# Layer 3 of a four-layer graph network: six GpSimd tiles split into two products, two more tiles on GpSimd, and a reordered head

## The chip, the cores and the metric

The kernel runs on the 8 cores of one Trainium2 chip. Each core computes one of the 8 batch entries and no core talks to another. The metric is the device time of the slowest core in microseconds (us), the median of several runs; lower is better.

## What is computed

The reference sends x, of shape 8 x 1024 x 128, through four graph layers, each with a layer norm and a ReLU ahead of it and a residual sum behind it. The change touches the fourth, layer 3, alone. It is a graph attention with 8 heads of 16 features whose scores are a sum of a source term and a destination term, under a leaky ReLU, and whose weights are masked and scaled by the adjacency matrix:

```python
h = jnp.maximum(_layernorm(x, axis=-1), 0.0)
x_proj = jnp.einsum('bnd,hdf->bhnf', h, W)
e_src = jnp.einsum('bhnf,hf->bhn', x_proj, a_src)
e_dst = jnp.einsum('bhnf,hf->bhn', x_proj, a_dst)
e = jax.nn.leaky_relu(e_src[..., :, None] + e_dst[..., None, :], 0.2)
e = e + (beta * jnp.log(prior + 1e-6))[:, None, :, :]      # prior is adj
e = jnp.where(adj > 0, e, neg_inf)
attn = jax.nn.softmax(e, axis=-1)
out = einsum('bhij,bhjf->bhif', attn, x_proj) ... @ W_out.T
```

## The kernel before, in words

**The factoring.** The exponential of the leaky ReLU of a sum is the larger of two products, each of a factor of the row i and a factor of the column j. Divided by what depends on i alone, the weight of edge (j, i) in head h becomes `edge[j, i] * max(r[i], c[j])`. Here `edge` holds the powers of the adjacency (zero where there is no edge), r is the row factor of the head, the same in all 128 partitions and 1024 elements long, and c is one number for each partition (`c3`). What is left of the column, `d3`, is multiplied into the values V: `v3` holds, for each block of 128 nodes and each head, 16 features, a column of `d3` for the sum of the weights, and zeros up to 32.

**Tiles and chunks.** A tile is the weights of one head for one block c of 128 nodes j (partitions) and all 1024 nodes i. There are 8 heads and 8 blocks, so 64 tiles. They are worked off in 16 chunks n of four tiles: n = 0 to 7 are the blocks of heads 0 to 3 (group 0), n = 8 to 15 those of heads 4 to 7 (group 1). In a chunk, k = 0 to 3 is the head in the group.

**Who makes a tile.** VectorE makes one in a single instruction (L1576): the maximum of the row factor in PSUM `slot[k]` with `c3`, times `edge`. A tile of GpSimd's takes two instructions of ScalarE and one of GpSimd, since GpSimd does not read PSUM: ScalarE writes `relu(r - c)` (L1121, with the negated c, `nc3`, as its bias) and adds c in a second pass (L1122); GpSimd multiplies by `edge` (L508). `by_gpsimd(n)` (L71) says which tiles are GpSimd's: k = 3 of every chunk, and k = 2 too in the chunks of `SHARED` (L64), 20 in all. VectorE makes the other 44. `POOL_ORDER` and `VECTOR_ORDER` (L78 to L84) are the two orders, written out by hand: VectorE's begins (0,2), (1,2), (0,0), (0,1), (1,0), (1,1), then goes by chunks, and by k over the last two chunks of each group.

**Buffers.** VectorE's tiles go round 12 buffers (`ring3`, L262) and GpSimd's round 8 (`pool_ring3`). A tile waits for the product of the chunk that used its buffer last (`pv3_done`): the 13th tile of VectorE for chunk 0, the 14th for chunk 1.

**TensorE.** For each chunk, and in each of the two halves of 512 columns, it adds four products of `v3` (128 x 32, one for each head) with the tiles into `acc` (L902). Head k of the group lands in the partitions 32k to 32k+31 of `acc`, so the four products use the four column groups of the array. A chunk is started when all its tiles are there. Ahead of the first chunk of each group one product with a single row goes over the whole of `acc` (L895). The row factors are spread over the partitions by TensorE (`row_factors`, L856): heads 2 and 3 first, into slot 2 and `acc`, then, when V is scaled and slots 0 and 1 are free, heads 0 and 1, then head 7 into `acc`. ScalarE keeps copies of the factors of 3, 7, 2 and 6 in SBUF for GpSimd's tiles (`keep_factors`, L1105). Ahead of chunk 5 (`REFILL`) TensorE waits for VectorE's last tile of each slot in group 0, (7,0), (7,1) and (7,2), and spreads heads 4, 5 and 6. ScalarE copies `acc` out after chunk 7 (L1132), with its tile of chunk 9 issued ahead of it. Ahead of chunk 13 (`G0_DONE`) TensorE transposes the sums of group 0, and VectorE normalises them behind its tile (15,1).

**The head.** TensorE makes, piece by piece of the transposed activations (`PIECES3`), the destination terms in all partitions (`d3(k)`, from which VectorE takes the maximum, L1508, `dmax3`), the source terms (`s3(k)`) and V with c's exponent (`v3_rows`, L818). VectorE subtracts the maximum from the source terms (`shift`, L1514), ScalarE takes their exponential into `tB` (L1097), of which the row factors are spread. From the last columns of V come `dm3` (L1534), then `c3` and `d3` (L1100, L1101), `nc3` (L1543), and `v3` (L1547, L1549). Lines that the steps touch:

```python
row_factors((2, 3), (slots[2], accs))       # L871
pe.wait_ge(S["v3_ready"], 1)
row_factors((0, 1), slots)                  # L873
pe.wait_ge(S["fac3_ready"], 1)
row_factors((7,), (accs,))                  # L875
```

Of the kernel before, what the change touches and what calls it, by code (L numbers as in the profile page):

```python
# [12 lines left out]
ALU = mybir.AluOpType  # L13
# [9 lines left out]
P = 128  # L23
# [40 lines left out]
SHARED = (3, 5, 9, 12)  # L64
# [22 lines left out]
def tiles_until(order, n):  # L87
# [55 lines left out]
    "p3_ready t3_ready p3_pool pv3_done o3_ready on3_psum on3_read cn3_ready cT3_psum cT3_ready o3_psum x_done")  # L143
# [29 lines left out]
def build(nc, a, out):  # L173
    with ExitStack() as ctx:
# [51 lines left out]

        bnst = sb("bnst", [P, T, 6])
# [100 lines left out]
        def tile3(n, k):  # L328

            if k in by_gpsimd(n):  # L330
                return pool_ring3[POOL_ORDER.index((n, k)) % len(pool_ring3)]
            return ring3[VECTOR_ORDER.index((n, k)) % len(ring3)]

# [178 lines left out]
        def _(pe):  # L512
# [287 lines left out]
            def layer3():  # L800
# [33 lines left out]
                s3(0)  # L834
# [6 lines left out]
                s3(1)  # L841
                s3(2)
                v3_rows(range(4, 6))
                pe.wait_ge(S["dmax3_ready"], 1)
                mm(acc[:, 0, 0:H3], ones[:], diag3[:], start=True, stop=True).then_inc(S["dmaxb3_psum"], 1)
                v3_rows(range(6, 8)).then_inc(S["v3_psum"], 1)
# [29 lines left out]
                for n in range(CHUNKS3):  # L876
# [22 lines left out]
                    pe.wait_ge(S["p3_pool"], tiles_until(POOL_ORDER, n))  # L899
                    for i in range(NH):  # L900
                        for h in range(4):
                            last = mm(sums3[32 * h:32 * h + 32, i * HALF:(i + 1) * HALF], v3[:, c, 4 * g + h, :],  # L902
                                      tile3(n, h)[:, i * HALF:(i + 1) * HALF],
                                      start=False, stop=(c == T - 1))
                        if n == CHUNKS3 - 1 and i == 0:
                            last.then_inc(S["pv3_done"], 1)
# [25 lines left out]
        def _(act):  # L932
# [151 lines left out]
            def layer3():  # L1084
# [9 lines left out]
                for i in range(2):  # L1094
                    cs = slice(i * HALF, (i + 1) * HALF)
                    act.wait_ge(S["s3_shifted"], i + 1)
                    go(tB[:, cs], tA[:, cs], ACT.Exp, scale=-(1 - ALPHA)).then_inc(S["r3_ready"], 1)  # L1097
                    if i == 0:
                        act.wait_ge(S["dm3_ready"], 1)
                        go(c3, dm3, ACT.Exp, scale=1 - ALPHA)  # L1100
                        go(d3, dm3, ACT.Exp, scale=ALPHA).then_inc(S["c3_ready"], 1)  # L1101
# [7 lines left out]
                keep_factors(3, accs)  # L1109
                for n in range(CHUNKS3):  # L1110
                    g, c = n // T, n % T
                    for k in by_gpsimd(n):
                        h = 4 * g + k
                        before = POOL_ORDER.index((n, k)) - len(pool_ring3)

                        if before >= 0:
                            act.wait_ge(S["pv3_done"], POOL_ORDER[before][0] + 1)

                        act.wait_ge(S["fac3_ready"], FACTORS_KEPT.index(h) + 1)
                        tile = tile3(n, k)  # L1120
                        link(go(tile, fac3[h], ACT.Relu, bias=nc3[:, c, h:h + 1]))  # L1121
                        go(tile, tile, ACT.Identity, bias=c3[:, c, h:h + 1]).then_inc(S["t3_ready"], 1)  # L1122
# [42 lines left out]
        def _(v):  # L1165
# [337 lines left out]
            def layer3():  # L1503
# [6 lines left out]
                def shift(i):  # L1510
# [18 lines left out]

                v.wait_ge(S["v3_psum"], 1)  # L1530
# [5 lines left out]

                shift(1)
# [6 lines left out]

                v.wait_ge(S["v3_zero"], 1)
                v.tensor_copy(v3[:, :, :, DH3], d3)  # L1547
                d3w = spread(d3.rearrange("p t h -> p (t h)"), DH3).rearrange("p (t h) f -> p t h f", h=H3)
                v.tensor_tensor(v3[:, :, :, 0:DH3], view[:, :, 0:P].rearrange("p t (h f) -> p t h f", h=H3), d3w,  # L1549
                                ALU.mult).then_inc(S["v3_ready"], 1)  # L1550
# [14 lines left out]
                for at, (n, k) in enumerate(VECTOR_ORDER):  # L1565
# [8 lines left out]
                    elif c == 0:  # L1574
                        v.wait_ge(S["r3_psum"], FACTORS_SPREAD.index(h) + 1)
                    v.scalar_tensor_tensor(out=tile3(n, k), in0=slot[k], scalar=c3[:, c, h:h + 1],  # L1576
                                           in1=edge[:, c, :], op0=ALU.max, op1=ALU.mult).then_inc(S["p3_ready"], 1)

# [66 lines left out]
```

## Time and profile before

| what | value |
|---|---|
| median of 3 runs | 295.33 us (295.06 to 295.95) |
| the profiled execution's own time | 295.45 us |
| its span on the slowest core, 5 | 293.3 us |
| spans of the 8 cores | 288.5 to 293.3 us |
| busy on core 5: TensorE, VectorE, ScalarE, GpSimd | 257.7, 239.4, 206.3, 184.8 us |
| mean granted TensorE clock of core 5 | 0.953 |

The span is the time from the first to the last instruction of the program on a core; the execution's own time, 295.45 us, is 2.15 us longer and is what the runs are measured by. Layer 3 takes about the last 77 us. In the profile PE is TensorE, DVE is VectorE, ACT is ScalarE and POOL is GpSimd, and Lnnn is a line of the kernel. One product of float32 stands as two matmul records, one for each of its two passes.

### The profile page before, as it was taken

What the parts mean: (1) busy time and instruction counts of PE and PEld (TensorE: products, weight loads), DVE (VectorE), ACT (ScalarE), POOL (GpSimd) and SP (SyncE); (2) the same over time, 40 slices, a digit from 0 to 9 for tenths busy, and PEclk for the clock granted to TensorE, in tenths of its full rate; (3) what the DMA queues carried; (4) which work ended last, traced back from release to release, by engine and by line L of the source; (5) the groups of instructions that cost most, each with busy time, mean ns of one, the idle gap of its engine ahead of it and who ended that gap; (6) DMA issues with size and microseconds to landing.
All of it is one profiled execution on the core that took longest, in us unless ns stands there. A gap on an engine that the chain in (4) does not pass through costs nothing.

```text
span 293.3 us, 5330 instructions; the slowest of 8 cores (288.5 to 293.3 us)
## 1 busy us (share of the span) xinstructions
PE 257.7 (88%) x2037; PEld 140.3 (48%) x2037; DVE 239.4 (82%) x439; ACT 206.3 (70%) x295; POOL 184.8 (63%) x130
## 2 busy tenths in 40 slices
PE   3989699999897889879699999999997498689885
PEld 3742122232143678856467777777764112113224
DVE  3397988889988498685899899999857998989953
ACT  1238757777769189855898878788734999679921
POOL 6563176774752500139969999999520689967950
PEclk9999979999997999999999999999999859787999
DMA  5998000000000020002430000000000000000001
GB/s 124 255 323 274 2 0 3 0 2 0 2 1 1 2 72 0 2 0 91 149 121 1 2 2 2 0 2 2 1 3 2 0 0 0 0 2 0 0 2 72
DMA packets 3912, 11.15 MB, mean 38 GB/s; under 512 B 688, under 2 KB 944, under 8 KB 3888
## 3 DMA queue, kind: packets, MB, share of 16 engines
q1 hardware_dynamic: 3600, 10.16, 11.1%
q10 hardware_dynamic: 288, 0.66, 0.8%
q8 instruction: 16, 0.26, 0.4%
q14 instruction: 8, 0.07, 0.1%
HBM read 10.29 MB, written 0.52 MB: 37 GB/s over the span
## 4 chain that ended last, share of the span: by engine, by line
PE 59%; DVE 19%; ACT 13%; issue 6%; POOL 2%; DVEq 0%; POOLq 0%; ACTq 0%
PE psum L522 11%; PE acc L902 8%; PE acc L753 6%; PE psum L731 6%; PE acc L641 5%; DVE ring L1576 3%; PE psum L617 3%; ACT ring L983 2%; PE psum L528 2%; PE acc L895 2%; ACT edge L1015 2%; ACT edge L1014 2%; PE psum L625 2%; DVE ring L1286 2%; DVE tiles L1576 1%
## 5 line engine op out<-in xcount | busy, mean ns | idle before, releaser
L508 POOL TENSOR_TENSOR tiles<-tiles,edge 128x1024 f32<-128x1024 f32 x20 | 46.8, 2370 | 18.3 <-ACT tiles L1122 18.3
L983 ACT ACTIVATE ring<-psum 128x1024 f32<-128x1024 f32 x32 | 31.1, 1021 | 18.7 <-PE psum L625 18.7
L1430 DVE CUSTOM_DVE_ANT_0 ring<-psum,maskB 128x1024 f32<-128x1024 f32 x32 | 38.8, 1217 | 0.0
L455 POOL TENSOR_TENSOR xs<-xs,tC 128x512 f32<-128x512 f32 x13 | 20.6, 1585 | 27.1 <-DVE tC L1299 27.1
L1055 ACT ACTIVATE ring<-ring,small 128x1024 f32<-128x1024 f32 x32 | 36.6, 1144 | 0.5 <-DVE small L1430 0.5
L902 PE MATMUL acc<-tiles,v 128*32 128x512 f32 x128 | 35.0, 692 | 1.1 <-POOL tiles L508 1.1
L522 PE MATMUL psum<-ident,ring 128*128 128x128 f32 x256 | 33.3, 273 | 0.0
L522 PEld LDWEIGHTS psum<-ident,ring 128*128 128x128 f32 x256 | 29.4, 140 | 5.2 <-issue 1.5
L469 POOL TENSOR_SCALAR maskB<-v 128x1024 bf16<-128x1024 int32 x8 | 28.9, 3636 | 4.3 <-issue 3.0
L1576 DVE SCALAR_TENSOR_TENSOR ring<-psum,vn,edge 128x1024 f32<-128x1024 f32 x24 | 29.1, 1276 | 2.9 <-issue 1.5
L902 PE MATMUL acc<-ring,v 128*32 128x512 f32 x96 | 28.1, 758 | 1.1 <-DVE hT L1576 1.1
L1289 DVE TENSOR_SCALAR ring<-ring 128x1024 f32<-128x1024 f32 x26 | 21.3, 824 | 6.6 <-ACT ring L983 6.2
L393 POOL TENSOR_SCALAR rstd<-mv 128x4 f32<-128x4 f32 (+2 forms) x11 | 2.6, 235 | 36.5 <-DVE mv L1188 30.9
L731 PE MATMUL psum<-stacks 128*128 128x512 f32 x64 | 22.8, 440 | 2.3 <-DVE small L1430 1.4
L1122 ACT ACTIVATE tiles<-tiles,vn 128x1024 f32<-128x1024 f32 x20 | 23.0, 1149 | 0.7
L641 PE MATMUL acc<-ring,ones 128*32 128x512 f32 x128 | 17.0, 605 | 3.5 <-DVE ring L1286 3.1
L617 PE MATMUL psum<-kq 32*128 32x512 f32 x128 | 19.2, 670 | 0.8 <-ACT ring L983 0.8
L753 PE MATMUL acc<-pair,vn 128*32 128x128 f32 x128 | 19.8, 278 | 0.0
L1121 ACT ACTIVATE tiles<-pair,vn 128x1024 f32<-128x1024 f32 x16 | 18.2, 1136 | 0.0
L641 PE MATMUL acc<-ring,vn 128*32 128x512 f32 x128 | 17.2, 609 | 1.0 <-DVE tC L1299 1.0
L440 POOL TENSOR_SCALAR pair<-maskB 128x512 f32<-128x512 bf16 x6 | 15.6, 2595 | 2.4 <-DVE maskB L1217 2.4
L483 POOL TENSOR_TENSOR edge<-edge,mask 128x1024 f32<-128x1024 f32 x8 | 17.0, 2144 | 0.0
(269 smaller groups left out, 684.4 us busy)
## 6 DMA issues: line engine op xcount, KB each, us to landing
edge<-in_adjT SPq DMA_DIRECT2D x8, 512.0 KB, 12.0
v<-in_adj SPq DMA_DIRECT2D x8, 512.0 KB, 3.3
rows<-in_rows ACTq DMA_DIRECT2D x1, 640.0 KB, 8.5
xin<-in_x SPq DMA_DIRECT2D x2, 256.0 KB, 3.6
out<-xs SPq DMA_DIRECT2D x2, 256.0 KB, 2.2
wT<-in_matrices SPq DMA_DIRECT2D x1, 320.0 KB, 13.1
wT<-in_matrices SPq DMA_DIRECT2D x1, 256.0 KB, 5.2
w<-in_L_gnn_W SPq DMA_DIRECT2D x2, 64.0 KB, 13.2
```

Source lines behind the costliest of these rows:

```text
L469: pool.tensor_scalar(maskB[:, c, :], adj_stage[:, c % 2, :].bitcast(I32), 0.0, -BIG, ALU.is_equal, ALU.mult).then_inc(S["maskN_ready"], 1)
L508: pool.tensor_tensor(tile, tile, edge[:, n % T, :], ALU.mult).then_inc(S["p3_pool"], 1)
L522: last = nc.tensor.transpose(dst[:, t * P:(t + 1) * P], src[:, t * P:(t + 1) * P], ident[:])
L617: last = mm(dst[h], k0T[hs, c * P:(c + 1) * P], q0T[hs, cols_q], start=True, stop=2 * n + h // 2 in CAPPED)
L641: last = mm(acc[h * DH0:(h + 1) * DH0, k, :], lhs, ring[:, (2 * m + h // 2) % RING, (h % 2) * HALF:(h % 2 + 1) * HALF], start=True, stop=True)
L731: last = mm(slot[1 - w % 2][:, cs], qs[:, h, blk * P:(blk + 1) * P], ks[:, h, cs], start=True, stop=True)
L753: last = mm(ctx2_at(blk)[h * DH0:(h + 1) * DH0], vn[:, c * P + h * DH0:c * P + (h + 1) * DH0], pT[(H0 * blk + h) % PT_RING][:, c * P:(c + ...
L902: last = mm(sums3[32 * h:32 * h + 32, i * HALF:(i + 1) * HALF], v3[:, c, 4 * g + h, :], tile3(n, h)[:, i * HALF:(i + 1) * HALF], start=Fal ...
L983: go(ring[:, u % RING, :], slot[slot0(u)], ACT.Exp, scale=SCALE).then_inc(S["e0_done"], 1)
L1055: go(ring[:, w % RING, :], ring[:, w % RING, :], ACT.Exp, scale=-1.0, bias=nm2[:, w:w + 1], accum_out=z2[:, w:w + 1]).then_inc(S["p2_ready ...
L1430: v.tensor_tensor_reduce(out=ring[:, w % RING, :], in0=slot[1 - w % 2], in1=maskB[:, w // H0, :], scale=-SCALE, scalar=-FLOOR, op0=ALU.add ...
L1576: v.scalar_tensor_tensor(out=tile3(n, k), in0=slot[k], scalar=c3[:, c, h:h + 1], in1=edge[:, c, :], op0=ALU.max, op1=ALU.mult).then_inc(S[ ...
```

## The change

Six of GpSimd's tiles are split (`SPLIT3`): (n, 3) for n = 0, 1, 2, 8, 9 and 10. Since `edge * max(r, c)` is `edge * relu(r - c) + c * edge`, ScalarE leaves the second pass over such a tile out and writes, instead, c times the values of the head (128 x 32, `v3_scaled`); TensorE adds the product of these with `edge` itself, in the same column group, ahead of the four of the chunk. `SHARED` has six chunks in place of four, so that GpSimd has 22 tiles and VectorE 42. Both orders follow from it by the same rules. In chunk 0 ScalarE makes the split tile directly from the factor in `acc` and keeps its copy behind it. In the head all three `s3` follow `d3(2)`, the rows of V of blocks 4 to 7 follow the sum of `dmax3`, `shift(1)` follows `shift(0)` directly, ScalarE takes both exponentials of the row before those of the column, and V is scaled (`values3`) behind VectorE's first tile rather than ahead of it.

```diff
...
 CHUNKS3 = H3 * T // 4
 REFILL = 3
-SHARED = (3, 5, 9, 12)
+SHARED = (2, 4, 6, 9, 11, 13)
+SPLIT3 = ((0, 3), (1, 3), (2, 3), (8, 3), (9, 3), (10, 3))
 G0_DONE = 13
 FACTORS_SPREAD = (2, 3, 0, 1, 7, 4, 5, 6)
 ROW_TILE = 32
...
     "r3_psum fac3_ready v3_ready "
-    "p3_ready t3_ready p3_pool pv3_done o3_ready on3_psum on3_read cn3_ready cT3_psum cT3_ready o3_psum x_done")
+    "p3_ready v3c_ready t3_ready p3_pool pv3_done o3_ready on3_psum on3_read cn3_ready cT3_psum cT3_ready o3_psum x_done")
 class Links:
...
         cn3 = hn[:]
         v3 = sb("v3", [P, T, H3, SLOT3])
+        v3_scaled = sb("v3_scaled", [P, len(SPLIT3), SLOT3])
         bnst = sb("bnst", [P, T, 6])
         mv = sb("mv", [P, T, 2])
         rstd, minus_half = (sb(n, [P, T]) for n in ("rstd", "minus_half"))
...
             if k in by_gpsimd(n):
                 return pool_ring3[POOL_ORDER.index((n, k)) % len(pool_ring3)]
             return ring3[VECTOR_ORDER.index((n, k)) % len(ring3)]
+
+        def v3c(n, k):
+
+            return v3_scaled[:, SPLIT3.index((n, k)), :]
         sums3 = acc[:].rearrange("p i c -> p (i c)")
...
                 pe.wait_ge(S["o2_read"], T)
                 d3(0)
                 piece_transposed(1)
-                s3(0)
                 v3_rows(range(0, 2))
                 d3(1)
                 piece_transposed(2)
                 v3_rows(range(2, 4))
                 pe.wait_ge(S["empty_ready"], 1)
                 d3(2)
-                s3(1)
-                s3(2)
-                v3_rows(range(4, 6))
+                for k in range(len(PIECES3)):
+                    s3(k)
                 pe.wait_ge(S["dmax3_ready"], 1)
                 mm(acc[:, 0, 0:H3], ones[:], diag3[:], start=True, stop=True).then_inc(S["dmaxb3_psum"], 1)
-                v3_rows(range(6, 8)).then_inc(S["v3_psum"], 1)
+                v3_rows(range(4, 8)).then_inc(S["v3_psum"], 1)
                 for k in range(len(PIECES3)):
                     last = mm(acc[:, 1, 0:P], hsum[:, k:k + 1].broadcast_to((P, P)), w3[:, 0:P],
                               start=(k == 0), stop=(k == len(PIECES3) - 1))
...
                     pe.wait_ge(S["p3_ready"], tiles_until(VECTOR_ORDER, n))
                     pe.wait_ge(S["p3_pool"], tiles_until(POOL_ORDER, n))
+                    split = [k for k in by_gpsimd(n) if (n, k) in SPLIT3]
+                    for k in split:
+                        pe.wait_ge(S["v3c_ready"], SPLIT3.index((n, k)) + 1)
                     for i in range(NH):
+                        for k in split:
+                            mm(sums3[32 * k:32 * k + 32, i * HALF:(i + 1) * HALF], v3c(n, k),
+                               edge[:, c, i * HALF:(i + 1) * HALF], start=False, stop=False)
                         for h in range(4):
                             last = mm(sums3[32 * h:32 * h + 32, i * HALF:(i + 1) * HALF], v3[:, c, 4 * g + h, :],
                                       tile3(n, h)[:, i * HALF:(i + 1) * HALF],
...
                     cs = slice(i * HALF, (i + 1) * HALF)
                     act.wait_ge(S["s3_shifted"], i + 1)
                     go(tB[:, cs], tA[:, cs], ACT.Exp, scale=-(1 - ALPHA)).then_inc(S["r3_ready"], 1)
-                    if i == 0:
-                        act.wait_ge(S["dm3_ready"], 1)
-                        go(c3, dm3, ACT.Exp, scale=1 - ALPHA)
-                        go(d3, dm3, ACT.Exp, scale=ALPHA).then_inc(S["c3_ready"], 1)
+                act.wait_ge(S["dm3_ready"], 1)
+                go(c3, dm3, ACT.Exp, scale=1 - ALPHA)
+                go(d3, dm3, ACT.Exp, scale=ALPHA).then_inc(S["c3_ready"], 1)
                 def keep_factors(h, src):
                     act.wait_ge(S["r3_psum"], FACTORS_SPREAD.index(h) + 1)
...
                 accs = acc[:].rearrange("p i c -> p (i c)")
                 act.wait_ge(S["nc3_ready"], 1)
-                keep_factors(3, accs)
                 for n in range(CHUNKS3):
                     g, c = n // T, n % T
                     for k in by_gpsimd(n):
...
                         if before >= 0:
                             act.wait_ge(S["pv3_done"], POOL_ORDER[before][0] + 1)
-                        act.wait_ge(S["fac3_ready"], FACTORS_KEPT.index(h) + 1)
+                        if n == 0:
+                            act.wait_ge(S["r3_psum"], FACTORS_SPREAD.index(h) + 1)
+                        else:
+                            act.wait_ge(S["fac3_ready"], FACTORS_KEPT.index(h) + 1)
                         tile = tile3(n, k)
-                        link(go(tile, fac3[h], ACT.Relu, bias=nc3[:, c, h:h + 1]))
-                        go(tile, tile, ACT.Identity, bias=c3[:, c, h:h + 1]).then_inc(S["t3_ready"], 1)
+                        factor = accs if n == 0 else fac3[h]
+                        if (n, k) in SPLIT3:
+
+                            go(tile, factor, ACT.Relu, bias=nc3[:, c, h:h + 1]).then_inc(S["t3_ready"], 1)
+                            if n == 0:
+                                keep_factors(3, accs)
+                                act.wait_ge(S["v3_ready"], 1)
+                            go(v3c(n, k), v3[:, c, h, :], ACT.Copy,
+                               scale=c3[:, c, h:h + 1]).then_inc(S["v3c_ready"], 1)
+                        else:
+                            link(go(tile, factor, ACT.Relu, bias=nc3[:, c, h:h + 1]))
+                            go(tile, tile, ACT.Identity, bias=c3[:, c, h:h + 1]).then_inc(S["t3_ready"], 1)
                     if n == 1:
                         keep_factors(7, accs)
...
                                 ALU.mult).then_inc(S["dmax3_ready"], 1)
                 shift(0)
+                shift(1)
                 v.wait_ge(S["v3_psum"], 1)
                 view = psum[:, 0:2, :].rearrange("p s (k c) -> p (s k) c", c=256)
                 v.wait_ge(S["dmaxb3_psum"], 1)
                 link(v.tensor_copy(dmaxb3[:], acc[:, 0, 0:H3]))
                 v.tensor_tensor(dm3, view[:, :, P:P + H3], repeat(dmaxb3[:], T),
                                 ALU.subtract).then_inc(S["dm3_ready"], 1)
-
-                shift(1)
                 v.wait_ge(S["hsum_psum"], 1)
                 v.tensor_copy(sums[:, :, 0:DH3], acc[:, 1, 0:P].rearrange("p (h f) -> p h f",
                               h=H3)).then_inc(S["sums3_read"], 1)
...
                 v.wait_ge(S["c3_ready"], 1)
                 v.tensor_scalar(nc3, c3, -1.0, None, ALU.mult).then_inc(S["nc3_ready"], 1)
-
-                v.wait_ge(S["v3_zero"], 1)
-                v.tensor_copy(v3[:, :, :, DH3], d3)
-                d3w = spread(d3.rearrange("p t h -> p (t h)"), DH3).rearrange("p (t h) f -> p t h f", h=H3)
-                v.tensor_tensor(v3[:, :, :, 0:DH3], view[:, :, 0:P].rearrange("p t (h f) -> p t h f", h=H3), d3w,
-                                ALU.mult).then_inc(S["v3_ready"], 1)
+                def values3():
+
+                    v.wait_ge(S["v3_zero"], 1)
+                    v.tensor_copy(v3[:, :, :, DH3], d3)
+                    d3w = spread(d3.rearrange("p t h -> p (t h)"), DH3).rearrange("p (t h) f -> p t h f", h=H3)
+                    v.tensor_tensor(v3[:, :, :, 0:DH3], view[:, :, 0:P].rearrange("p t (h f) -> p t h f", h=H3), d3w,
+                                    ALU.mult).then_inc(S["v3_ready"], 1)
                 def normalise(g, i):
...
                         v.wait_ge(S["r3_psum"], FACTORS_SPREAD.index(h) + 1)
                     v.scalar_tensor_tensor(out=tile3(n, k), in0=slot[k], scalar=c3[:, c, h:h + 1],
                                            in1=edge[:, c, :], op0=ALU.max, op1=ALU.mult).then_inc(S["p3_ready"], 1)
+                    if at == 0:
+                        values3()
                     if (n, k) == (CHUNKS3 - 1, 1):
                         v.wait_ge(S["on3_psum"], 1)
```

## Rows read from the trace of the kernel before

**Rows 1.** Spans of the cores: the slowest, with its mean granted clock.

```profile
core 5: 293.3 us, clock 0.953
```

**Rows 2.** The chain of waits, core 5: start, length, what.

```profile
281.66 3.69 PE acc L902 x32
```

**Rows 3.** GpSimd in order of time, layer 3, core 5.

```profile
229.43 4.67 POOL L508 TENSOR_TENSOR tiles<-tiles,edge 128x1024 f32<-128x1024 f32 x2 [11.83 <-ACT tiles L1122]
235.63 20.98 POOL L508 TENSOR_TENSOR tiles<-tiles,edge 128x1024 f32<-128x1024 f32 x9 [1.52 <-ACT tiles L1122]
259.45 4.72 POOL L508 TENSOR_TENSOR tiles<-tiles,edge 128x1024 f32<-128x1024 f32 x2 [2.84 <-ACT tiles L1122]
266.26 16.40 POOL L508 TENSOR_TENSOR tiles<-tiles,edge 128x1024 f32<-128x1024 f32 x7 [2.10 <-ACT tiles L1122]
```

**Rows 4.** TensorE clock by stretch, core 5: busy time of each engine, granted clock (PEclk).

```profile
228.00:232.00 4.00, 0.10 (x2) 0.00 (x0) 4.00 (x5) 3.93 (x5) 2.57 (x2) 1.00 0.00 0
232.00:236.20 4.20, 3.73 (x8) 1.18 (x8) 4.20 (x4) 4.17 (x5) 2.67 (x2) 0.50 0.00 0
236.20:242.20 6.00, 6.00 (x33) 1.41 (x36) 5.24 (x5) 5.90 (x7) 6.00 (x3) 0.50 0.00 0
242.20:252.40 10.20, 7.85 (x64) 2.03 (x56) 9.47 (x8) 10.04 (x11) 10.20 (x6) 1.00 0.00 0
252.40:259.20 6.80, 5.54 (x22) 1.29 (x24) 6.11 (x6) 4.08 (x4) 4.21 (x2) 0.50 0.01 2
...
266.00:269.50 3.50, 3.50 (x20) 0.95 (x24) 3.15 (x4) 3.44 (x5) 3.24 (x2) 0.52 0.00 0
```

**Rows 5.** The same for one stretch of core 1, from its first L902 on.

```profile
233.80:236.70 2.90, 2.90 (x17) 0.79 (x20) 2.90 (x4) 2.83 (x4) 2.90 (x2) 0.50 0.00 0
```

**Rows 6.** TensorE in order of time, core 5.

```profile
222.61 0.83 PE L848 MATMUL acc<-w,hsum 128*128 128x128 f32 x6
...
232.47 3.77 PE L895 MATMUL acc<-maskB,vn 1*128 1x512 f32 x4 [4.37 <-ACT pair L1105]
...
237.03 1.07 PE L902 MATMUL acc<-ring,v 128*32 128x512 f32 x3
...
237.89 1.07 PE L902 MATMUL acc<-ring,v 128*32 128x512 f32 x3
...
243.48 0.59 PE L902 MATMUL acc<-hT,v 128*32 128x512 f32 x1
...
243.91 0.59 PE L902 MATMUL acc<-hT,v 128*32 128x512 f32 x1
...
264.02 1.98 PE L895 MATMUL acc<-maskB,vn 1*128 1x512 f32 x4 [1.15 <-ACT tA L1132]
...
277.65 1.09 PE L517 MATMUL psum<-ident,tA 128*128 128x128 f32 x8
```

**Rows 7.** VectorE in order of time, core 5.

```profile
223.81 0.28 DVE L1539 COPY vn<-acc 128x128 f32<-128x128 f32 x1
...
224.21 1.22 DVE L1549 TENSOR_TENSOR v<-psum,vn 128x1024 f32<-128x1024 f32 x1
225.85 7.24 DVE L1576 SCALAR_TENSOR_TENSOR ring<-psum,vn,edge 128x1024 f32<-128x1024 f32 x6 [0.43 <-PE acc L856]
...
242.93 6.05 DVE L1576 SCALAR_TENSOR_TENSOR ring<-psum,vn,edge 128x1024 f32<-128x1024 f32 x5 [1.49 <-issue]
...
279.42 0.69 DVE L1559 TENSOR_TENSOR hn<-psum,vn 128x512 f32<-128x512 f32 x1
```

**Rows 8.** ScalarE in order of time, core 5.

```profile
223.43 0.24 ACT L1101 ACTIVATE vn<-vn 128x64 f32<-128x64 f32 x1
223.93 0.63 ACT L1097 ACTIVATE tB<-tA 128x512 f32<-128x512 f32 x1 [0.26 <-DVE tA L1514]
...
225.90 1.02 ACT L1105 ACTIVATE pair<-acc 128x1024 f32<-128x1024 f32 x1 [1.34 <-PE acc L856]
...
228.14 1.15 ACT L1122 ACTIVATE tiles<-tiles,vn 128x1024 f32<-128x1024 f32 x1
```

## The prediction

> **What bounds the kernel now.** The spans of the cores name core 5 as the slowest [rows 1]. The chain of waits shows what to read: TensorE's products L902 and VectorE's tiles take turns to the end, and the last products end at 281.66 + 3.69 = 285.35 us [rows 2]. What follows is a fixed tail that the change leaves alone. GpSimd's order of time shows an engine nearly as late, its last tile ending at 282.66, but with four pauses: the first tile comes at 229.43, then 1.52, 2.84 and 2.10 us are lost to ScalarE, 6.5 in all [rows 3]. These the change is after.
>
> The table of stretches shows what the busy shares hide: TensorE's clock. It falls to 1.2 GHz at about 232, after four microseconds with almost no product, and stays there through L895, which leaves no gap, and the first 6.0 us of L902 [rows 4]. It falls again in the refill of the slots and at 266. On core 1 it came back 2.9 us after the first L902 [rows 5]. A pass of the four column groups takes 0.86 us at 1.2 GHz (237.89 less 237.03) and 0.43 at 2.4 (243.91 less 243.48) [rows 6], so a chunk, four passes, takes 3.4 or 1.7 us. At the low clock TensorE is late enough to stop VectorE: its 14th tile waits 1.49 us for chunk 1 to free a buffer [rows 7].
>
> **The change part by part** (core 5, worked against its 293.3 us span; the profiled run is 2.15 us more, and 0.12 above the median).
>
> *Head.* No work is removed. The row factors now wait for the exponential of the second half, ended at 223.93 + 0.63 = 224.56 [rows 8]; its shift goes ahead of `dm3`, so it is off the path. Next comes the copy L1539, behind L848, which ended at 223.44 [rows 6, 7]. So the gain is between 0 and 224.56 − 223.44 − 0.3 for the copy = 0.8 us. I take 0.55, as L848 itself hardly moves: `s3(0)` leaves the path to the maximum and joins the one to V. The first tile starts at 225.3 instead of 225.85.
>
> *V scaled behind a tile.* On VectorE L1547 and L1549 were hidden ahead of a 0.43 us wait. Now they lie, L1549 with 1.22 us and the small L1547 with an estimated 0.13, 1.35 together, between tiles one and two. Queued behind them is every later tile, and on TensorE heads 0, 1 and 7. Tiles come every 1.19 us: the 6.05 for five hold four spacings and one tile of 1.28 [rows 7]. VectorE has two fewer, −2.4, so it nets −1.6 if nothing stops it.
>
> *GpSimd.* Two more tiles at 2.33 us add 4.7. It starts at about 226.4, 3.0 us earlier, as one pass of ScalarE (1.1) replaces a copy and two passes [rows 8]. The copies of 7 and 2 and two passes then hold tile three: V is ready at 225.3 + 1.2 + 1.35 = 227.85; the factors 0, 1 and 7 take 2.2 more, 230.05; copies to 232.1; passes to 234.3. From there 20 tiles without a pause end at 234.3 + 46.6 = 280.9, against 282.66.
>
> *ScalarE.* Six second passes go, 1.15 each less the 0.1 by which passes overlap. A 128 x 32 copy comes for each; the nearest row is 0.24 for 128 x 64. It may cost 0.15 to 0.3, and I take 0.2, hidden by GpSimd, which needs 2.33 a tile against ScalarE's 2.2. If that cover goes, the twelfth tile and the next are late by such tenths.
>
> **The sum.** L895 starts behind the copy of 7 at 231.1, 1.4 earlier, and at the low clock takes 3.7, to 234.85. Chunk 0 begins. If the clock returns 6.0 us later, as in [rows 4], seven passes are at 0.86 and one at 0.43: 241.3; chunk 1 at 244.7, chunk 2 at 248.1. VectorE's 14th tile, due at 242.2, waits for 245.0: 2.8 us lost, not 1.49. Eight tiles on, 254.6, it has (7,2); before it was nine tiles on from 242.93, 253.7. The refill of 6 ends at 255.7; the clock should hold here, since TensorE works without a break until 251.5, where from 242.20 to 252.40 it was busy for 7.85 of 10.20 us [rows 4], so chunks 5 to 7 take 1.7 each: 260.8. Copy of `acc` 262.0, L895 as at 264.02 [rows 6], 264.1: chunk 8 starts 1.9 us earlier than before. Then the clock is low again for 3.5 us as in the last of [rows 4]: chunk 8 ends at 269.3, 9 and 10 at 276.1, 11 and 12 at 279.5. The transposes (1.09) end at 280.6, and the normalising behind them (its product 0.69 in [rows 7], with the reciprocal and the semaphores an estimated 1.2), the last two tiles (2.4) and the last chunk with its semaphore (2.0) end at 286.3, not 285.35: +0.95. If the clock takes 6.0 us to return there as well, 1.25 more. I take the middle, +1.6: 295.45 + 1.6 − 0.12 = **297.0 us**. TensorE, not GpSimd, then closes the kernel. Its own range is 295 to 299.
>
> **The rivals.**
>
> *The clock stays down through the split chunks: about 313.* In half of a split chunk's passes one column group of four works. [rows 4] show that an engine without a gap need not get its clock back: L895 ran 3.7 us with one row of the array. Against it: those were one row, these have all 128. The Trainium skill (TensorE: Matmul & The Clock Gate, Part 1) makes the half rate the default that activity releases; taken so that any product is activity, the clock returns as in the forecast. If the quarter does not count, chunks 0 to 2 end at 234.85 + 3 × 6.8 = 255.3, 3 and 4 at 260.4. The refill and chunks 5 to 7 give 268.2, L895 271.3, three more chunks at 6.8 give 291.7, 11 and 12 296.8, and 6.7 for the end as above 303.5: +18, 313.5. In one group of chunks alone it costs half, 304.
>
> *Faster, GpSimd the bound: 292.6.* If the clock is high from L895 on (TensorE's gaps in the head shrink from 4.4 us to some 2.5 and 1.2), L895 ends at 233.1 and the three chunks at 243.3; the 14th tile waits for nothing. Chunks 5 to 7 end at 257.9, 8 to 10 at 271.2. VectorE is done by 279.5, GpSimd at 280.9, and the last chunk at 282.7: −2.7. It decides once chunk 1 is out by 242.2 and chunk 12 by 277. Extra products that cost nothing end here too. Against it stands the clock of both L895 stretches on this core. With one of the two late, −1.
>
> *The change doesn't relieve GpSimd: 295.3.* If the third tile comes two microseconds later than 234.3, GpSimd ends at 282.9 as before and the time is within 0.3%.
>
> **How the numbers follow.** A measurement of this kernel can tell 0.3%, 0.9 us, from no change. Forecast and its surroundings above 296.2: 0.38. Clock down through a group: 0.3. Within 0.9 us of before, GpSimd or TensorE landing where they were: 0.12. Faster: 0.2. So slower has 0.68. The range runs from the fastest case, a little inside the unknown copy and head prices, to the low-clock case in both groups: 292.8 to 314. What is left out, under 292.8 and above 314, has 0.15.
>
> **What would show it.** Chunk 0's products: eight passes each for column group 3, or four. The granted clock at chunks 0 to 2 and 8 to 10: back within the first (forecast), never (rival), never down (faster). VectorE's 14th tile waiting for L902 about 2.8 us. GpSimd's first tile near 226.4, its third near 234.3, no pause at the twelfth. The last tiles of VectorE behind the transposes. The prediction is wrong if the last chunk waits for GpSimd, or if a split chunk takes 1.7 us.

## The result and the profile after

The changed kernel takes 299.12 us (median of 4 runs, 298.98 to 299.20), the kernel before on the same chips 295.37. The ratio is 1.0143, with a 95% interval of 1.010 to 1.0186: **slower by 1.4%**, 3.75 us by the medians and 4.2 by the ratio. The forecast was 297.0, slower by 1.6, in a range of 292.8 to 314. Some executions of any of these kernels are slow ones, with the cores of a die at a lower granted clock or a time over 1.5% above the fastest; ratios and medians here are of the others.

The spans of the cores, the first view, put core 6 level with cores 0 and 3 at the end:

```profile
core 0: 296.9 us, clock 0.966
...
core 4: 292.4 us, clock 0.970
...
core 6: 296.9 us, clock 0.966
```

Core 6 is the one read from here on; its layer 3 begins 0.3 us later than that of core 5 before (the first transposes L545 at 215.03 us, against 214.72). GpSimd in order of time, which answers to [rows 3]:

```profile
227.24 2.36 POOL L514 TENSOR_TENSOR tiles<-tiles,edge 128x1024 f32<-128x1024 f32 x1 [9.33 <-ACT tiles L1135]
229.93 2.34 POOL L514 TENSOR_TENSOR tiles<-tiles,edge 128x1024 f32<-128x1024 f32 x1 [0.33 <-ACT tiles L1135]
236.28 23.34 POOL L514 TENSOR_TENSOR tiles<-tiles,edge 128x1024 f32<-128x1024 f32 x10 [4.00 <-ACT tiles L1143]
261.17 23.37 POOL L514 TENSOR_TENSOR tiles<-tiles,edge 128x1024 f32<-128x1024 f32 x10 [1.55 <-ACT tiles L1143]
```

It starts 2.2 us earlier than before, but the third tile waits until 236.28, and the 22nd ends at 284.54. The busy time and clock by stretch, for [rows 4]; the columns are TensorE, its weight loads, VectorE, ScalarE, GpSimd, the granted clock and the DMA share:

```profile
225.90:228.50 2.60, 0.00 (x0) 0.00 (x0) 2.56 (x4) 2.04 (x3) 1.26 (x1) 1.00 0.00 0
229.00:232.97 3.97, 2.85 (x12) 0.68 (x4) 3.35 (x4) 2.14 (x4) 2.94 (x2) 0.50 0.00 0
232.97:236.70 3.73, 3.73 (x8) 1.19 (x8) 3.73 (x4) 3.67 (x4) 0.42 (x1) 0.50 0.00 0
236.70:242.60 5.90, 5.90 (x23) 1.28 (x26) 5.57 (x5) 5.83 (x7) 5.90 (x3) 0.50 0.00 0
242.60:266.50 23.90, 22.02 (x146) 6.25 (x139) 21.00 (x18) 19.60 (x22) 22.35 (x11) 1.00 0.00 1
266.50:269.95 3.45, 3.45 (x18) 0.75 (x11) 3.45 (x4) 3.42 (x4) 3.45 (x2) 0.51 0.00 0
```

From 225.90 to 228.50 TensorE does nothing, and right behind it the clock is at 1.2 GHz, three microseconds earlier than on core 5 before. It comes back 5.9 us into chunk 0 and stays up through the refill of the slots, where it had fallen before. TensorE's own order of time, for [rows 6] (the line numbers are those of the changed kernel; L860 is `row_factors`, L899 the one-row product, L909 the extra product, L912 the four of a chunk):

```profile
223.40 0.83 PE L852 MATMUL acc<-w,hsum 128*128 128x128 f32 x6
...
228.51 1.66 PE L860 MATMUL psum<-tB,ident 32*128 32x512 f32 x8 [2.66 <-DVE v L1570]
229.93 1.92 PE L860 MATMUL acc<-tB,ident 32*128 32x512 f32 x4
232.97 3.78 PE L899 MATMUL acc<-maskB,vn 1*128 1x512 f32 x4 [1.12 <-ACT pair L1114]
236.68 1.06 PE L909 MATMUL acc<-edge,v_scaled 128*32 128x512 f32 x1
236.69 1.07 PE L912 MATMUL acc<-ring,v 128*32 128x512 f32 x3
237.53 1.06 PE L909 MATMUL acc<-edge,v_scaled 128*32 128x512 f32 x1
237.54 1.07 PE L912 MATMUL acc<-ring,v 128*32 128x512 f32 x3
238.39 1.06 PE L912 MATMUL acc<-tiles,v 128*32 128x512 f32 x1
238.39 1.07 PE L912 MATMUL acc<-ring,v 128*32 128x512 f32 x3
239.24 1.06 PE L912 MATMUL acc<-tiles,v 128*32 128x512 f32 x1
239.25 1.07 PE L912 MATMUL acc<-ring,v 128*32 128x512 f32 x3
240.09 1.92 PE L909 MATMUL acc<-edge,v_scaled 128*32 128x512 f32 x2
241.80 1.02 PE L912 MATMUL acc<-tiles,v 128*32 128x512 f32 x1
```

Chunk 0's passes can be counted here. Column group 3 has two of L909, two of its own tile, two of L909, then two more from 241.80: eight. The products of heads 0 to 2 (`ring`) are through after four. VectorE, for [rows 7]:

```profile
227.24 1.22 DVE L1570 TENSOR_TENSOR v<-psum,vn 128x1024 f32<-128x1024 f32 x1
...
243.35 1.28 DVE L1597 SCALAR_TENSOR_TENSOR ring<-psum,vn,edge 128x1024 f32<-128x1024 f32 x1 [1.09 <-PE acc L912]
246.79 6.05 DVE L1597 SCALAR_TENSOR_TENSOR ring<-psum,vn,edge 128x1024 f32<-128x1024 f32 x5 [2.15 <-PE acc L912]
...
282.61 0.36 DVE L1578 RECIPROCAL vn<-psum 128x32 f32<-128x32 f32 x1 [1.84 <-PE psum L523]
```

In group 0 it waits for a free buffer for 1.09 + 2.15 us, where it had waited 1.49, and before the normalising 1.84 us for the transposes of TensorE. The end of the chain of waits, for [rows 2]:

```profile
277.26 4.29 PE acc L912 x31
281.55 1.04 PE psum L523 x8
...
283.91 1.29 DVE ring L1597
...
285.25 3.68 PE acc L912 x32
```

The last products end at 288.93 us, 3.58 later than before. TensorE is on the path without a break from chunk 8 to the transposes.

The metric takes the slowest core alone, and the cores do not start layer 3 together. Measured on each core by itself, from the first product of the row factors (L856, now L860) to the last product of chunk 15, which is called the loop's length from here on, the kernel before takes 58.2 to 60.7 us, in the middle 59.2; the changed one takes 64.2 on seven cores and 62.4 on core 4. The change thus costs 5.0 us on the middle core. It costs 3.5 from core 5 to core 6, since core 5 had the longest loop of the kernel before; there the clock came back 6.0 us into chunk 0, on the other seven cores 2.7 to 3.6. The forecast was worked on that core alone.

### The profile page after: what moved, and what is told of

It is laid out like the page before. It is cut to its first block, busy times and chain, and to the rows that moved or that the text cites. A ratio compares the mean times of both kernels' runs of the same rounds, so it can differ in the third digit from the quotient of the medians.

```text
span 296.9 us, 5374 instructions; the slowest of 8 cores (292.4 to 296.9 us)
## 1 busy us (share of the span) xinstructions
PE 264.0 (89%) x2053; PEld 143.1 (48%) x2061; DVE 239.1 (81%) x437; ACT 205.3 (69%) x299; POOL 189.4 (64%) x132
## 4 chain that ended last, share of the span: by engine, by line
PE 64%; DVE 17%; ACT 11%; issue 4%; POOL 2%; DVEq 0%; POOLq 0%; ACTq 0%
PE psum L528 11%; PE acc L912 9%; PE acc L759 6%; PE psum L737 6%; PE acc L647 5%; PE acc L909 4%; PE psum L623 3%; PE psum L534 2%; DVE ring L1310 2%; ACT ring L993 2%; PE acc L899 2%; ACT edge L1025 2%; ACT edge L1024 2%; DVE maskB L1238 2%; PE psum L551 1%
## 5 line engine op out<-in xcount | busy, mean ns | idle before, releaser
L514 POOL TENSOR_TENSOR tiles<-tiles,edge 128x1024 f32<-128x1024 f32 x22 | 51.4, 2379 | 15.2 <-ACT tiles L1135 9.7
L912 PE MATMUL acc<-tiles,v 128*32 128x512 f32 x136 | 34.9, 630 | 0.0
L1310 DVE TENSOR_SCALAR ring<-ring 128x1024 f32<-128x1024 f32 x26 | 22.8, 882 | 5.2 <-ACT ring L993 4.8
L912 PE MATMUL acc<-ring,v 128*32 128x512 f32 x96 | 26.0, 682 | 0.8 <-DVE ring L1597 0.8
L623 PE MATMUL psum<-kq 32*128 32x512 f32 x128 | 18.3, 639 | 0.8 <-ACT ring L993 0.8
L1143 ACT ACTIVATE tiles<-tiles,vn 128x1024 f32<-128x1024 f32 x16 | 18.4, 1149 | 0.5
L1597 DVE SCALAR_TENSOR_TENSOR tiles<-psum,vn,edge 128x1024 f32<-128x1024 f32 x12 | 14.7, 1277 | 1.5 <-PE acc L912 1.5
```

Of the source, the lines that this page charges most:

```text
L514: pool.tensor_tensor(tile, tile, edge[:, n % T, :], ALU.mult).then_inc(S["p3_pool"], 1)
L1310: v.tensor_scalar(tile, tile, E_LO, E_HI, ALU.max, ALU.min).then_inc(S["p0_ready"], 1)
```

## The experiments

Three theories of the cause stood before the runs. **T**: TensorE closes the kernel and its 24 extra passes are the cost. **H**: the head is the cost, with V scaled behind a tile and the clock low for the factors. **G**: GpSimd's two more tiles are the cost. All ratios are to the kernel before on the same chip; the changed kernel's is 1.0143.

| kernel | tiles split | tiles on GpSimd | V scaled | one-row product | ratio (95%) | median, us |
|---|---|---|---|---|---|---|
| changed | 6 | 22 | behind | first | 1.0143 (1.0100 to 1.0186) | 299.12 |
| e1 | 0 | 22 | behind | first | 1.0030 (1.0006 to 1.0054) | 296.13 |
| e2 | 6 | 20 | ahead, old head | first | 1.0099 (1.0078 to 1.0120) | 298.28 |
| e3 | 0 | 20 | behind | first | 1.0007 (0.9990 to 1.0024) | 295.90 |
| e4 | 0 | 22 | ahead, old head | first | 1.0013 (0.9989 to 1.0037) | 295.82 |
| e5 | 6 | 22 | ahead | first | 1.0001 (0.9988 to 1.0015) | 295.41 |
| e6 | 0 | 20 | ahead | first | 0.9955 (0.9938 to 0.9972) | 293.96 |
| e7 | 0 | 20 | ahead, old head | fifth chunk | 0.9929 (0.9899 to 0.9959) | 293.36 |
| e8 | 6 | 22 | behind | fifth chunk | 1.0005 (0.9983 to 1.0027) | 295.34 |
| e9 | 0 | 20 | ahead | fifth chunk | 0.9916 (0.9896 to 0.9936) | 292.69 |
| e10 | 0 | 22 | ahead | fifth chunk | 1.0031 (1.0004 to 1.0057) | 295.69 |
| e11 | 6 | 22 | ahead | fifth chunk | 0.9917 (0.9895 to 0.9940) | 292.98 |
| e12 | 3 (group 0) | 22 | behind | first | 1.0073 (1.0054 to 1.0092) | 297.49 |

"V scaled" is ahead of VectorE's first tile or behind it. "Old head" is the order of the head's products as before; all others have the new one. "First" is ahead of the first chunk of each group. In these terms the kernel before has no split, 20 tiles, V ahead with the old head, and the one-row product first.

**e1, the split undone in the changed kernel.**

```diff
-SPLIT3 = ((0, 3), (1, 3), (2, 3), (8, 3), (9, 3), (10, 3))
+SPLIT3 = ()
```

> The changed kernel with the split taken out alone: no tile is split, GpSimd keeps 22 tiles, the head stays as changed. Theory T (TensorE closes the kernel; the 24 extra passes, 10.3 us at 2.4 GHz, are the cost): chunks 0 to 2 and 8 to 10 take four passes again, TensorE is never the last by more than a chunk, and what binds is GpSimd with 22 tiles at 2.33 us: from about 237 on 20 tiles and two short pauses, end at 285 to 286, time 296 to 297.5, 2 to 3 us under the changed kernel. Theory H (the head, with V scaled behind a tile and the clock low for the factors, is the cost): within 0.5 us of the changed kernel, 298.6 to 299.6. Theory G (GpSimd's 22 tiles are the cost): 299 or more, since ScalarE has six passes more.

Measured 1.0030: the split costs 1.1% of the changed kernel's time, 3.3 us by the ratios and 3.0 by the medians, as T expected. H is not the whole, nor is G. In chunk 0 the run keeps the changed order: ScalarE works from `acc` and copies factor 3 behind its first pass.

**e2, the split alone.**

```diff
+SPLIT3 = ((0, 3), (1, 3), (2, 3), (8, 3), (9, 3), (10, 3))
...
+                            mm(sums3[32 * k:32 * k + 32, ...], v3c(n, k), edge[:, c, ...], start=False, stop=False)
...
+                            go(v3c(n, k), v3[:, c, h, :], ACT.Copy, scale=c3[:, c, h:h + 1])
```

> The kernel before with the six tiles split and nothing else: 20 tiles on GpSimd, head as before. Theory T: TensorE has the same 24 extra passes and starts chunk 0 at about the same time as in the changed kernel, VectorE has two more tiles: 299 to 301. Theory H: 295 to 296, as the head is that of before. Theory G: 294 to 295.5, as GpSimd loses its pauses and gets no tile.

Measured 1.0099, 298.28 us, a little under T's stretch and far from H's and G's. One premise of T's was wrong: chunk 0 starts at 233.09 on the slowest core, 3.6 us ahead of the changed kernel's, as V is not behind a tile, and 3.1 ahead of that before, as ScalarE has two passes fewer ahead of its copy of factor 7. The split costs 1.0% all the same. GpSimd did lose its first pause, and it gained nothing. Its order of time in e2:

```profile
228.50 25.63 POOL L514 TENSOR_TENSOR tiles<-tiles,edge 128x1024 f32<-128x1024 f32 x11 [10.65 <-ACT tiles L1134]
258.76 20.99 POOL L514 TENSOR_TENSOR tiles<-tiles,edge 128x1024 f32<-128x1024 f32 x9 [4.63 <-ACT tiles L1141]
```

It is done at 279.75, 2.9 us earlier than before, and the kernel is slower all the same.

**e3, both changes to the head alone**, and **e6, the order of its products alone.**

```diff
-                s3(0)
                 v3_rows(range(0, 2))
...
-                s3(1)
-                s3(2)
-                v3_rows(range(4, 6))
+                for k in range(len(PIECES3)):
+                    s3(k)
...
-                v3_rows(range(6, 8)).then_inc(S["v3_psum"], 1)
+                v3_rows(range(4, 8)).then_inc(S["v3_psum"], 1)
# and in e3 alone, in VectorE's loop
+                    if at == 0:
+                        values3()
```

> The kernel before with both changes to the head and nothing else: 20 tiles on GpSimd, no split. Theory T: the first tile comes some 0.2 to 0.5 us earlier, VectorE loses 1.35 us for V, and heads 0, 1 and 7 are spread at the low clock: 295.5 to 297, a part of the loss. Theory H: 298 to 299.5, all of it. Theory G: 295 to 296.

> The kernel before with only the order of the head's products, shifts and exponentials changed; V scaled ahead of the first tile. The first tile comes 0 to 0.3 us earlier and nothing else moves: Theory T 294.8 to 295.8. Theory H, if this half of the head is the cost: 297 or more.

e3 measured 1.0007, 295.90 us, no change that can be told: it lies in T's stretch and in G's, and rules out H as the whole. e6 gave 0.9955, faster by 1.3 us, more than either theory had. So the two halves of the head are of opposite sign: the order of the products is worth 0.45%, and scaling V behind a tile costs 0.5% even without a split.

**e4, two more tiles on GpSimd alone.**

```diff
-SHARED = (3, 5, 9, 12)
+SHARED = (2, 4, 6, 9, 11, 13)
```

> The kernel before with six shared chunks in place of four (22 tiles on GpSimd, 42 on VectorE), no split, head as before. Theory G: GpSimd ended at 282.7 with 20 tiles; two more at 2.33 us end at about 287, and the last chunk behind it adds 1.7: 298 to 299.5. Theory T: GpSimd is near the bound as well, 296 to 299; this run sets the price of the two tiles without the split's relief. Theory H: 294 to 295.5, VectorE being the bound and relieved of 2.4 us.

Measured 1.0013, 295.82 us, just under T's stretch. G falls: the two tiles cost nothing by themselves that can be told. That G's arithmetic was wrong shows in GpSimd's order of time in e4:

```profile
229.14 4.66 POOL L508 TENSOR_TENSOR tiles<-tiles,edge 128x1024 f32<-128x1024 f32 x2 [11.84 <-ACT tiles L1122]
235.49 28.01 POOL L508 TENSOR_TENSOR tiles<-tiles,edge 128x1024 f32<-128x1024 f32 x12 [1.68 <-ACT tiles L1122]
264.17 18.71 POOL L508 TENSOR_TENSOR tiles<-tiles,edge 128x1024 f32<-128x1024 f32 x8 [0.68 <-ACT tiles L1122]
```

The three pauses of 1.52, 2.84 and 2.10 us [rows 3] are 1.68 and 0.68 here, without any split: with a tile more in chunks 2, 4 and 6, the engine has work over the time in which ScalarE copies factors. It ends at 282.88, where it ended before, and is the bound here: chunk 15 waits for its last tile. The relief from those pauses was there for nothing.

**e5, V scaled ahead of the first tile in the changed kernel.**

```diff
-                    if at == 0:
-                        values3()
...
+                values3()
+
                 def normalise(g, i):
```

> The changed kernel with V scaled ahead of VectorE's first tile, as before; all else as changed. Theory T: V's 1.35 us go into the 1.25 us in which VectorE waits for the row factors, heads 0, 1 and 7 are spread without the 2.66 us gap on TensorE, mostly at the high clock, chunk 0 starts 2 to 3 us earlier: 296.5 to 298, and the rest of the loss stays. Theory H: 295 to 296. If the placing of V is indifferent: 299.

Measured 1.0001, 295.41 us: the place of V is worth 1.4% in the changed kernel, all of its loss. That is more than T expected, and it is the one run that falls into H's stretch: the place of V is as much a part of the cost as the extra passes are. The stretches of e5's core 5:

```profile
226.00:232.40 6.40, 4.18 (x17) 1.28 (x18) 6.40 (x6) 6.33 (x8) 4.67 (x2) 1.00 0.00 0
232.50:235.90 3.40, 3.40 (x17) 0.78 (x17) 3.40 (x4) 3.37 (x5) 2.11 (x1) 0.50 0.00 0
235.90:259.80 23.90, 21.79 (x143) 6.24 (x139) 23.90 (x21) 22.39 (x24) 23.90 (x12) 1.00 0.00 1
```

and its TensorE at the same place:

```profile
226.02 1.14 PE L860 MATMUL psum<-tB,ident 32*128 32x512 f32 x8
228.12 1.13 PE L860 MATMUL acc<-tB,ident 32*128 32x512 f32 x4 [0.95 <-ACT pair L1114]
230.49 1.98 PE L899 MATMUL acc<-maskB,vn 1*128 1x512 f32 x4 [1.24 <-ACT pair L1114]
232.39 1.00 PE L909 MATMUL acc<-edge,v_scaled 128*32 128x512 f32 x1
```

The gap of 2.66 us is gone, the factors take their time at the high clock, and so does L899, 1.98 us in place of 3.78. Chunk 0 starts at 232.39, 4.3 us earlier than in the changed kernel, with the same head, and is at the low clock for 3.4 us, not 5.9. VectorE's 13th and 14th tiles then wait for nothing:

```profile
240.30 7.23 DVE L1599 SCALAR_TENSOR_TENSOR ring<-psum,vn,edge 128x1024 f32<-128x1024 f32 x6
```

TensorE, with the split chunks of both groups, is still the one that closes e5; its last products end at 285.28, 3.65 us earlier than in the changed kernel.

**e7 and e8, the one-row product of each group moved to its fifth chunk**, in the kernel before and in the changed one.

```diff
+EMPTY_AT = (4, 4)
...
+                    if c == EMPTY_AT[g]:
                         for i in range(NH):
                             mm(sums3[:, ...], sv3[0:1, g * P:(g + 1) * P],
-                               empty_row[:, ...], start=True, stop=False)
+                               empty_row[:, ...], start=False, stop=False)
...
-                                      start=False, stop=(c == T - 1))
+                                      start=(c == 0), stop=(c == T - 1))
```

In e8 the extra product of the first chunk starts the sums of its own column group.

> The kernel before with the one-row product of each group (L895, 3.77 us at the low clock, 1.98 at the high one) moved from ahead of the group's first chunk to ahead of its fifth; the first chunk's products start the sums. Theory T (TensorE, and its clock, hold the loop up in chunks 0 to 2 and 8 to 10): chunk 0 starts at 232.5 rather than 236.2, VectorE's wait of 1.49 us goes, the copy out of the sums and chunk 8 come earlier: 292.5 to 294.5. If VectorE and GpSimd bind alone: 295 to 295.6.

> The changed kernel with the same move of the one-row product. Theory T: here TensorE is the bound in both groups, so at least the 3.8 us and 2.0 us of the two products go from the start of the groups and come back at the high clock where TensorE has slack: 295 to 297, a larger gain than in the kernel before. Theory H or G: 298.5 to 299.5.

e7 gave 0.9929 and e8 1.0005, which is 1.4% under the changed kernel. Both are as T expected, and H's stretch for e8 is ruled out. The kernel before was thus held up by TensorE too, at the place where the change adds to its work: in e7 chunk 0 starts 7.9 us after the first factor product on every core, where it was 11.6, and on its slowest core VectorE's 14th tile waits for nothing. In e8 the end passes to GpSimd; its order of time:

```profile
236.31 46.74 POOL L515 TENSOR_TENSOR tiles<-tiles,edge 128x1024 f32<-128x1024 f32 x20 [4.09 <-ACT tiles L1145]
```

The twenty last tiles run without a pause but begin at 236.31, since ScalarE's copies wait for the factors that V's place made late. That is H's cost, by the other road.

**e9, e10 and e11** put the parts together: e9 is e6 with the late one-row product, e10 is e9 with 22 tiles, and e11 is e5 with the late one-row product. **e12** keeps the split in group 0 alone.

```diff
-SPLIT3 = ((0, 3), (1, 3), (2, 3), (8, 3), (9, 3), (10, 3))
+SPLIT3 = ((0, 3), (1, 3), (2, 3))
```

> The kernel before with the head's products reordered (V ahead of the first tile) and the one-row product ahead of the fifth chunk of each group; no split, 20 tiles on GpSimd. Each alone gave 0.9955 and 0.9929. If TensorE's lateness in the first chunks is what both shorten, the gains partly overlap, since GpSimd and VectorE then bind: 0.989 to 0.993, 292.2 to 293.4 us. If they are independent: 0.988.

> The last kernel with 22 tiles on GpSimd in place of 20. With TensorE on time GpSimd binds: its 22 tiles cannot end before about 282.5, 2 us later than 20 would: 294 to 295.5. If VectorE binds, its two tiles fewer are worth up to 2.4 us: 291.5.

> The changed kernel with V scaled ahead of the first tile and the one-row product late; split and 22 tiles as changed. GpSimd runs from about 233.8 without a pause to 280.5 as in the run with V ahead, and TensorE, 24 extra passes and all, should now be on time: 292.5 to 294. If the extra passes still bind in group 1: 294.5 to 295.5.

> The changed kernel with the split of chunks 8, 9 and 10 taken out, that of 0, 1 and 2 kept. Theory T: of the 3.3 us that the splits cost in all, the second group has no time left to make its part good and should carry most of it: 296.3 to 297.5. If the first group carries it: 298.3 to 299.

e9 gave 0.9916 and e11 0.9917: both beat both kernels, by 2.5 us over the one before. Neither beats the other. e9 lay at the middle of its stretch: the two gains overlap. e10, at 1.0031, lay just above its stretch; its executions spread more than those of any other kernel, from 294.25 to 297.97 us, so its ratio and its median differ. GpSimd is its bound, with the same two pauses as in e4:

```profile
235.82 28.03 POOL L509 TENSOR_TENSOR tiles<-tiles,edge 128x1024 f32<-128x1024 f32 x12 [1.67 <-ACT tiles L1121]
264.52 18.69 POOL L509 TENSOR_TENSOR tiles<-tiles,edge 128x1024 f32<-128x1024 f32 x8 [0.67 <-ACT tiles L1121]
```

The loop's length shows it without the spread: it is 60.6 us on every core of e10, 60.6 to 60.7 on every core of e4, 57.8 on every core of e11, and 57.5 to 57.9 on those of e9. With no split, 22 tiles give the same length whether TensorE is held up (e4) or not (e10). So the split does have a worth, when TensorE has room for it: 1.1% (e11 against e10, each with its own interval of about 0.25%), 0.9% by the medians, 2.8 us of the loop. The end of the chain of waits of e11's core 2:

```profile
234.02 42.07 POOL tiles L515 x18
...
278.43 2.34 POOL tiles L515
...
280.90 1.96 PE acc L914 x16
```

and its clock over the whole loop:

```profile
231.10:246.00 14.90, 14.20 (x83) 4.35 (x83) 14.90 (x13) 14.67 (x15) 13.08 (x7) 1.00 0.00 0
246.00:262.00 16.00, 13.55 (x97) 3.61 (x96) 16.00 (x15) 14.62 (x17) 16.00 (x7) 1.00 0.01 1
262.00:283.00 21.00, 19.89 (x136) 6.06 (x135) 15.51 (x15) 14.22 (x15) 18.76 (x9) 1.00 0.00 1
```

This is the "faster" rival, with GpSimd as the bound: third tile at 234.02 (234.3 in the prediction), last at 280.77 (280.9), last products 282.86 (282.7). e12, at 1.0073, lies between the changed kernel and e1, 1.6 us under the one and 1.4 over the other by the medians, 0.70% and 0.43% by the ratios; 297.49 is at the upper edge of the stretch in which the second group carries most. Both groups carry a real part of the split's cost, and how unevenly these intervals can't tell.

## Why the prediction was half right

The direction and the mechanism held: TensorE, with its extra passes, closes the kernel, and the time moved beyond the noise. The size did not hold: +1.6 us was forecast, some 3.8 measured. The sum itself came to 286.3 for the last products, and 0.65 was added for a later return of the clock in group 1, which did not come; they ended at 288.93, 2.6 later. Core 6's later start is 0.3 of that, the head 0.3, the clock of the factors 1.2, and the end 0.8. Point by point:

- **A split chunk takes eight passes.** Right, counted above at the low clock; at the high one L909 comes at 271.09, 272.81 and 274.52, so that half a split chunk takes 1.7 us. The floor of nothing is out. e1 puts the whole of the split at 3.3 us.
- **The clock comes back within the first split chunks.** Right: after 5.9 us in group 0 (6.0 forecast), and it was low for 3.45 in group 1 (3.5). The rival near 313 is refuted. That the first agrees to 0.1 us is in part luck: on the eight cores the clock came back 3.1 to 5.9 us into chunk 0, and before the change after 2.7 to 6.0. The trace agrees with the rule of the Trainium skill (TensorE: Matmul & The Clock Gate, Part 1) that activity releases the half rate: of the seven passes up to then on core 6, two had one column group alone at work, and the clock came back all the same.
- **The head gains 0.55 us.** Wrong. The first tile came at 225.94, not 225.3. The step that failed is that "L848 itself hardly moves": it moved from 222.61 to 223.40, of which 0.3 is the core's later start, because all three `s3` and V's last blocks now stand ahead of it. From the first transposes of layer 3 to the first factor product it takes 9.67 us where it took 9.89: the head gained 0.2.
- **The factors 0, 1 and 7 take 2.2 us.** This is the step that cost most of the size. I moved V behind a tile, counted its 1.35 us on VectorE and the delay on TensorE, and left the factors at the high clock. The delay is a gap of 2.66 us in TensorE's work; the clock falls right behind it, the factors take 3.34 us (228.51 to 231.85), and L895 begins at 232.97 instead of 231.1. Of these 1.87 us the head and the core's start are 0.64, and the clock 1.2. Everything up to chunk 8 then runs 1.8 to 1.9 us behind the sum: chunk 0 at 236.68 for 234.85, chunk 8 at 265.94 for 264.1. I had even named the shrinking gaps of the head as what speaks for the faster case; it was the one gap that grew that counted. e5 shows it, with L899 at the high clock as well.
- **VectorE's 14th tile loses 2.8 us.** Measured 1.09 at the 13th and 2.15 at the 14th, 3.2.
- **The end.** From chunk 8 to the last products I had 22.2 us, measured 23.0; the last two chunks, and not one, stood behind VectorE's tile (14,2), and 3.68 us follow it. [rows 2] had the same, 3.69 us, which is two chunks of four passes at 0.43; the sum took it for one.
- **GpSimd.** Start at 227.24 for 226.4, third tile at 236.28 for 234.3, and a pause of 1.55 at the 13th tile where I had none: ScalarE was idle for 3.37 us ahead of its copy of factor 6, which came with TensorE's late refill. It ended at 284.54, still not the bound.
- **"Nets −1.6" on VectorE, if nothing stops it.** It was stopped. That V behind a tile is cheap was the reasoning of one engine; e3 against e6 shows that it costs 0.5% without the split, and e5 against the changed kernel 1.4% with it.

The costs do not add up as separate terms. Out of the changed kernel the split's removal takes 1.1%, V's placing 1.4% and the moved one-row product 1.4%, 3.9% in all where the loss is 1.4%. All three take work or delay from TensorE in the first chunks of a group. In e1 and e8 GpSimd is then the bound, with its last tile ending at 283.93 and 283.05; in e5 TensorE still is. What is not settled is how the 0.45% of e6 comes about. The head gives 0.2 us of it. The rest lies, in the profiled executions, in the clock: on core 5 before it comes back 6.0 us into chunk 0, on e6's slowest core, 7, 2.9 us into it, and the loop's length has the same spread over the cores in both, 58.2 to 60.7 and 58.2 to 60.6. That the order of the products brings the clock back earlier is not shown.

## What to carry to other kernels

Before work is given to an engine because its share is low, look at when it is late: here TensorE had slack on average, but was behind in the chunks in which the split put its passes, and the profile of before said so (a wait of another engine's 14th tile). A delay that opens a gap on TensorE is to be costed twice, as the gap and as everything behind it at the lower clock. And when a bound is relieved, look at the cheap rearrangement first: moving a one-row product of which nothing is needed before the group's end gained 0.7%, where the whole change lost 1.4%.

## What the runs showed of the hardware

Products of other column groups overtake one that waits for its own group. In chunk 0 the extra product of the second half stands in the program ahead of the second-half products of heads 0 to 2, yet these start at 238.39 and the extra one at 240.09. The head start is one product, though, and the chunk ends with its own column group's last: the chunk still takes eight passes.

The one-row product kept TensorE busy for 3.7 us on every core of the kernel before and of the changed one without the clock coming back, while passes with one column group of all 128 rows, in turn with passes of four, had it back 3.1 to 5.9 us into chunk 0, the unsplit chunks of before in 2.7 to 6.0.

The gap that V behind a tile opens brings the fall of the clock forward, and not on one core only. In the five kernels with V behind (changed, e1, e3, e8, e12) it fell 3.2 to 5.1 us after the first factor product on all 40 cores. In the nine with V ahead it fell that early, at 4.5 to 5.2 us, on 20 of 72 cores, at 6.4 to 8.2 on 46, and not ahead of group 0 at all on six cores of e11. An early fall thus went with the gap each time, but came without it too. In e11 TensorE was idle for 1.70 us ahead of chunk 0 on every core: on core 2 the clock did not fall at all from 226 to 283.5 us, and on cores 5 and 6 it fell within that gap. What tells these cores apart isn't shown.
